# The last tile of the projection x W (53 nodes) as two products side by side on the column halves of TensorE

### Which function is being tuned?

```python
def _L0_gnn_ref(x, edge_index, W, att_src, att_dst, bias):   # N=3125, H=4, C=256, D_IN=1024
    xp = (x @ W).reshape(N, H, C)
    a_src = jnp.einsum('nhc,hc->nh', xp, att_src)
    a_dst = jnp.einsum('nhc,hc->nh', xp, att_dst)
    ...                                    # softmax over each node's incoming edges and its self loop
    msgs = xp[src] * alpha[:, :, None]
    out = jax.ops.segment_sum(msgs, dst, num_segments=N)
    return jax.nn.relu(out.reshape(N, H * C) + bias)

x = _layernorm(x + _L0_gnn_ref(...), axis=-1)
x = _layernorm(x + _L1_gnn_ref(...), axis=-1)
```

### What was edited?

The matmuls of tile 24 take 64 rows of nodes instead of 128 and write the two halves of the output columns to the two halves of the PSUM partitions of one bank. The bias is added and the tile stored in two parts, 53 rows each. The table has 3125 rows, and the later stage reads 53 rows of the last tile.

```diff
-    xp_t = nc.dram_tensor("xp_table", (NP, D), F32, kind="Internal").ap()
+    xp_t = nc.dram_tensor("xp_table", (N, D), F32, kind="Internal").ap()
...
                         for k in range(k0, k1):
                             for i in range(2):
+                                if isinstance(u, int) and u == NT - 1:
+                                    last = nc.tensor.matmul(
+                                        psum[WN * i:WN * (i + 1), 2 * r], xT_all[:, u, k, 0:WN],
+                                        w_sb[:, k, i * 512:(i + 1) * 512], start=(k == 0), stop=(k == KD - 1))
+                                    continue
...
-                    evict_xp(24, 0, 12)
+                    dve.wait_ge(s_xp, NT)
+                    dve.wait_ge(s_xs[0], 16 * 12)
+                    for i in range(2):
+                        half = slice(WN * i, WN * (i + 1))
+                        last = nc.vector.tensor_tensor(xp_st[half, 0, 0:512], psum[half, 0, :],
+                                                       bias_bc[half, i * 512:(i + 1) * 512], ALU.add)
+                    last.then_inc(s_xe, 1)
...
-                    pipelined(sp, NT, [(0, store_xp)], 2, 2)
+                    pipelined(sp, NT - 1, [(0, store_xp)], 2, 2)
+                    sp.wait_ge(s_xe, NT)
+                    for i in range(2):
+                        sp.dma_start(xp_t[(NT - 1) * P:N, i * 512:(i + 1) * 512],
+                                     xp_st[WN * i:WN * i + N_LAST, 0, 0:512]).then_inc(s_last_xp, 16)
...
-                        gather.wait(s_xs[i], 16 * ((NT + 1 - i) // 2))
+                        gather.wait(s_xs[i], 16 * ((NT - 1) // 2))
+                    gather.wait(s_last_xp, 32)
...
-                                        dve.wait_ge(s_xs[i], 16 * ((NT + 1 - i) // 2))
+                                        dve.wait_ge(s_xs[i], 16 * ((NT - 1) // 2))
+                                    dve.wait_ge(s_last_xp, 32)
...
-                        sp.dma_start(xpt[:, s3, :], xp_t[bass.ds(t * P, P), :]).then_inc(s_ld[s3], 16)
+                        sp.dma_start(xpt[0:rows, s3, :], xp_t[bass.ds(t * P, rows), :]).then_inc(s_ld[s3], 16)
```

More of the change, by code:

```diff
@@ L823, in gnn_kernel @@
         s_r = [[sem(f"p2_r{i}_{j}") for j in range(U)] for i in range(3)]
+        s_last_xp = sem("p1_last_xp")
+        assert N_LAST <= WN and NT % 2
         rows = w_sb[:].rearrange("p (g j) n -> p g j n", g=2)
```

### What does the profiler show before the change?

The page is one execution under the profiler, slowest core; times in us unless marked ns, Lnnn a source line. Parts: engine busy times, 40 slices in busy tenths (PEclk is TensorE's granted clock), DMA queues, the critical chain, the costliest instruction groups (busy, mean ns, idle before and its releaser), DMA issues. The chain is left out here.

```text
span 2865.3 us, 50800 instructions
## 1 busy us (share of the span) xinstructions
PE 1967.5 (69%) x10899; PEld 1296.2 (45%) x10900; DVE 1629.0 (57%) x4159; ACT 864.3 (30%) x2922; POOL 1315.5 (46%) x1375
## 2 busy tenths in 40 slices
PE   5413239999677667777767873576767767389977
PEld 4201014444354445544546752354545545367633
DVE  5302017775755555555558963454444446889997
ACT  3000000001356666666656742000000000255545
POOL 1676760000266566666641118266666660266620
PEclk9755569999889999999988996887777879699989
DMA  7101112332288888888879944566667664377747
GB/s 294 43 4 27 15 21 87 96 89 72 85 293 288 283 289 287 288 286 287 290 234 321 307 163 139 144 192 191 190 181 189 193 181 139 134 243 255 252 127 231
DMA packets 253700, 532.17 MB, mean 186 GB/s; under 512 B 50181, under 2 KB 145422, under 8 KB 253574
## 3 DMA queue, kind: packets, MB, share of 16 engines
q0 software_dynamic: 95376, 276.01, 31.0%
q1 hardware_dynamic: 120934, 221.11, 23.2%
q10 hardware_dynamic: 37296, 33.96, 4.9%
HBM read 441.40 MB, written 102.49 MB: 190 GB/s over the span
## 5 line engine op out<-in xcount | busy, mean ns | idle before, releaser
L1249 ACT ACTIVATE wone<-onehot,w 128x64 f32<-128x64 f32 x1760 | 434.3, 334 | 288.4 <-DVE onehot L1295 169.9
L157 POOL DMA_INDIRECT acc<-xl_table,csrc x392 | 400.0, 1020 | 249.1 <-issue 117.2
L1266 PE MATMUL banks<-w_sb,wone 128*64 128x256 f32 x2368 | 338.6, 410 | 146.8 <-DVE acc L1291 56.4
L972 PE MATMUL banks<-w_sb,acc 128*128 128x512 f32 x768 | 382.4, 637 | 43.4 <-issue 43.4
L1727 PE MATMUL banks<-xr_parts,onehot_t 128*128 x1320 | 232.9, 322 | 242.1 <-issue 187.1
L157 POOL DMA_INDIRECT w_sb<-xp_table,isrc x296 | 294.6, 995 | 181.5 <-PE banks L1269 101.0
L1755 DVE SCALAR_TENSOR_TENSOR prod<-banks,att_relu 128x1024 f32<-128x1024 f32 x110 | 134.6, 1224 | 346.2 <-ACT w L1691 244.6
L1291 DVE TENSOR_TENSOR acc<-banks,acc 128x512 f32 x440 | 304.2, 691 | 0.3 <-issue 0.3
L1727 PEld LDWEIGHTS banks<-xr_parts,onehot_t 128*128 128x128 bf16 x1320 | 141.2, 107 | 341.6 <-issue 298.5
L157 POOL DMA_INDIRECT ga<-a_src_table,csrc x240 | 239.3, 997 | 98.0 <-issue 79.7
L1732 PE MATMUL banks<-acc,ident 128*128 x880 | 265.1, 453 | 8.4 <-POOL tabs L1642 4.3
(11 more groups left out here) (324 smaller groups left out, 2811.9 us busy)
## 6 DMA issues: line engine op xcount, KB each, us to landing
edge_rows<-acc SPq DMA_DIRECT2D x440, 130.0 KB
rows<-edge_rows SPq DMA_DIRECT2D x55, 1040.0 KB, 4.9
lt_bc<-local_dst ACTq DMA_DIRECT2D x110, 128.0 KB
lt<-local_dst ACTq DMA_DIRECT2D x110, 128.0 KB
xp_table<-xp_st SPq DMA_DIRECT2D x25, 512.0 KB
w<-acc SPq DMA_DIRECT2D x100, 128.0 KB, 4.0
xpt<-xp_table SPq DMA_DIRECT2D x25, 512.0 KB, 5.4
x_table<-y POOLq DMA_DIRECT2D x25, 512.0 KB, 7.0
```

What stands on the lines that cost most here:

```text
L157: return self.pool.indirect_dma_start(out, None, table, bass.IndirectOffsetOnAxis(ap=idx, axis=0), bounds_check=self.bound, oob_is_err=False)
L972: last = nc.tensor.matmul(psum[:, 2 * r + i], xT_all[:, u, k, :], w_sb[:, k, i * 512:(i + 1) * 512], start=(k == 0), stop=(k == KD - 1))
L1249: last = nc.scalar.activation(wone[:, s, j, h, :], onehot[:, s, j, :], ACT.Copy, scale=w9[:, bass.ds(g * U + j, 1), h:h + 1].rearrange("p ...
L1266: nc.tensor.matmul(psum[WN * a:WN * (a + 1), j, k * C:(k + 1) * C], wone[:, s, j, h, :], slots[r][:, j, h * C:(h + 1) * C], start=True, st ...
```

### How long did it take before?

| what | value |
|---|---|
| median of 3 runs | 2876.56 us (2870.1 to 2886.68) |
| profiled execution, its own time | 2867.04 us |
| its span | 2865.3 us |
| busy: TensorE matmul, VectorE, ScalarE, GpSimd | 69%, 57%, 30%, 46% |
| granted TensorE clock, mean of the span | 0.859 of full speed |
| 755 to 768 us: TensorE busy, granted clock | 10.11 of 13 us, 0.97 |
| 768 to 774 us: TensorE busy, granted clock | 0 of 6 us, 0.50 |
| 774 to 800 us: granted clock, DMA | 0.63, 320 GB/s |
| 800 to 1490 us: granted clock, DMA | 0.95, 285 GB/s |
| 1490 to 1600 us: granted clock, DMA | 0.86, 290 GB/s |

### What was expected?

Three of tile 24's four slices were taken to lie on the path that sets when the gathers begin, and everything later follows. The terms summed to 3 us of 2876.6, so 2873 us was predicted, range 2864 to 2884.

### Did it help?

Change in run time: +0.44%.

The changed kernel is slower: 2892.73 us median against 2879.49 us, ratio 1.0044, 95% interval 1.0032 to 1.0056, from 28 runs of each.

What follows compares the result with a forecast made beforehand.

Steps and rivals of the forecast that it cites:

- A slice of the product halves: End of the edge-weight stage: each slice of tile 24's product takes about 1.8 us instead of 3.6, 5.4 us over three.
- Part of it is not kept, the gathers could start some 3 us earlier: End of the edge-weight stage: of 5.4 us about 4.2 stay on ScalarE's path; first gather some 3 us earlier, about 770.
- The third group of transposes: End of the edge-weight stage: the third transposes must wait for VectorE's copy of the first, leaving about 4.2 us of 5.4.
- VectorE does not become the last: End of the edge-weight stage: VectorE was forecast to become last, with clears of 1.76 us, its end about 2 us earlier.
- The stores landing 1 to 3 us before today's: Before the gathers: the last tile's two stores, after VectorE's bias add, land 1 to 3 us earlier than before the change.
- The smaller read of the last tile: Later stage: reading 212 KB instead of 512 for the last tile gives at most 1 us more at 290 GB/s.
- The way to slower that was named: Start of the gathers: TensorE at half clock longer, twenty edge tiles losing 0.6 us each, 2887 us; slower by over 0.5%: 0.06.

### Why was the prediction wrong?

The changed kernel took 2892.73 us against 2879.49, slower by 0.44%, where 2873 us, a gain of about 3 us, was forecast. The main cause is the row count of three small DMA transfers, not the product. The change cuts the last tile's stores and its read-back to the 53 real rows, and each then crawls at about the pace of one DMA engine: the stores' queue took 5.9% of sixteen engines' time while they were under way. The stores of 53 rows cost 7.3 us (22.6 us from VectorE's last subtraction in the edge-weight stage to the first row gather, against 15.3 with 64 rows), the read-back 10.0 us (196.4 us from the end of the gather stage to VectorE's last tile in the later stage, against 186.4). With 64-row stores and the read-back as 48 and 5 rows, and the side-by-side product kept, the ratio to before fell from 1.0044 to 0.9982 (0.9964 to 1.0001), which is no loss and not yet a proven gain; with the product left as before and only the transfers cut to 53 rows it was 1.0056 (1.0038 to 1.0074).

- **A slice of the product halves.** Right: eight records take 1.94 us instead of 3.61, where 1.8 was forecast.
- **Part of it is not kept, the gathers could start some 3 us earlier.** Right in size. Against VectorE's last subtraction ScalarE ends 4.1 us earlier (4.2 forecast), VectorE's bias add 2.1 us earlier (2 forecast), GpSimd enters the next stage 3.8 us earlier, and with 64-row stores the first gather comes 3.1 us earlier than before. The third group of transposes that bring the weights back does wait for VectorE's copy, 0.51 us, as the prediction had it. One part did not come: VectorE does not become the last, its add ends at 773.14 us and ScalarE's clears at 773.80.
- **"The stores landing 1 to 3 us before today's".** Here the prediction failed. It took the stores to behave like those of 128 rows, with fewer bytes. They were issued at 773.2 to 773.9 us and the first gather waited until 785.18, 8.18 us after GpSimd was ready. The DMA view shows 22 to 30 GB/s and 5.9% of sixteen engines' time in that stretch. Made 64 rows high, the same stores landed in 2.3 us. So the first gather came 4.3 us later than before, although the product had given 3 us. The term was forecast as a gain of 3 us and measured as a loss of 4.3.
- **The smaller read of the last tile, forecast as at most 1 us more of gain.** It failed in the same way, and costs more. It priced the read by its bytes at 290 GB/s. VectorE's wait for the last tile grew from 1.82 to 10.37 us, and the stretch up to it from 187.0 to 196.4 us. Read as 48 and 5 rows the wait was 0.80 us and the stretch 186.4, which is the small gain forecast. Read in one transfer of 53 rows it lost 9.4 us.
- **The way to slower that was named, a lower clock at the start of the gathers.** Its 2887 us lies near the outcome, but it isn't what happened. The granted clock was 0.50 in the first 10 us after the first gather both before and after, and over the first 50 us it was 0.78 before and 0.80 after. The gather stage took 713 to 715 us in four kernels of one set, three with the halved product and one with the whole, and the kernel with the halved product and mended transfers isn't slower than before.

The rows to see it in were there before the change: x's own last tile is loaded as 53 rows, 212 KB, and VectorE already waited 1.82 us for it, 15.2 us after its issue, where the full 512 KB tiles of the table landed in a median of 5.4 us. The Trainium skill, "DMA: Bandwidth & Descriptors", section "Why a DMA increments its semaphore by 16 and not by 1", says that a transfer uses the largest number of engines up to 16 that divides the size of the slowest dimension of both sides. By that rule 53 rows, a prime, get one engine, and 64 or 48 rows get sixteen. The traces agree: 5.9% of sixteen engines' time with 53 rows, and 24.1% of it over a stretch of 4.6 us with 64, where 128 KB landed in 2.3 us; one engine could give no more than 6.25%. How many engines the 5-row transfer used, no run here shows by itself.

### What carries over to other kernels?

Look at a transfer's row count as well as its bytes: here two stores of 53 rows of 2 KB took about 10 us and two of 64 rows 2.3 us each. So try a padded remainder (here 64 rows) or a split one (here 48 and 5), and look at the GB/s of a stretch where it runs alone. When a kernel is trimmed to its real rows in several places at once, price each transfer by the nearest transfer of the same row count in the trace, not by bytes over bandwidth: x's 53 rows were there, 15.2 us from issue to use. And a gain upstream is kept only if the next thing waited for comes earlier too: here GpSimd was ready 3.8 us sooner and then waited 8.2.

### What did the runs show of the hardware?

- A transfer of 53 rows delays a later one of 53 rows on the same queue. x's last 53 rows were in one transfer in every kernel; with the table's 53 rows issued ahead of them, VectorE waited 10.2 to 10.4 us (three kernels); with those as 128 rows or as 48 and 5 it waited 0.5 to 1.8 us (three kernels).
- Float32 products of 512 columns on the two column halves run at nearly twice the pace, 3.61 to 1.94 us for the same eight records, both at a granted clock of 1.00. At 0.50 the halved slice took 3.68 us (two kernels).
- The gather stage drifts by more than the whole effect: 723.9 and 727.9 us in the first two traces, 712.7 to 715.0 in the four of the experiments. A difference of two spans (28 us here) is no measure of a change this small; stretches between two events outside that stage gave all five measured ratios within their intervals.
